# Long convolution over eight cores: stacked scores times a Toeplitz mask, or outer products times Toeplitz rows

### Which function is being tuned?

```python
def _L0_xattn_ref(k, v, q, ssm_kernel, D, head_dim):      # k = v = ctx, q = layernorm(x)
    kv = jnp.einsum('bhil,bhjl->bijhl', k_, v_)
    kv_f = jnp.fft.rfft(kv, n=fft_size)
    kernel_f = jnp.fft.rfft(ssm_kernel, n=fft_size)
    y = jnp.fft.irfft(kv_f * kernel_f, n=fft_size)[..., :L]
    out = y + kv * D[None, None, None, :, None]
    out = jnp.einsum('bijhl,bhil->bjhl', out, q_)
...
x = x + _L0_xattn_ref(ctx_2048, ctx_2048, _layernorm(x, axis=-1), L0_xattn_ssm_kernel, L0_xattn_D, 8)
x = x + _L0_ffn_ref(_layernorm(x, axis=-1), ...)          # 16 experts, two picked per token, and 2 shared ones
x = x + _L1_xattn_ref(_layernorm(x, axis=-1), ctx_2048, mask, mask, Wq, bq, Wk, bk, Wv, bv)
x = x + _L1_ffn_ref(_layernorm(x, axis=-1), W_fc, W_proj) # ternary weights
```

### Which lines change?

The convolution is computed in the order of the reference. With ctx turned (positions on the partitions) the outer products of each head, 64 per batch row, are made by broadcast multiplies, four calls on VectorE for the first 8 heads and four on GpSimd for the others. TensorE multiplies them in f32 with the Toeplitz rows, 128 + 256 columns per head. The normalised x is spread over the same 128 rows by matmuls with 0/1 matrices of 32 rows, copied to SBUF by ScalarE, and multiplied in by VectorE; matmuls of 64 rows sum over i and put the heads back in place. D is applied on its own, with one f32 matmul and two VectorE operations. The bf16 split of ctx and of x, its trip through DRAM, the stacking of queries, `vz` and the diagonals of the mask are gone. x and ctx_t are loaded first, x's norm stands ahead of three of VectorE's four outer products, and the later loads are reordered: `pick_q` and the ternary weights behind the convolution, w_fc and w_proj being put over `tmat` and `kv`. The roundings of the ternary weights stand two experts later. The matmuls that keep TensorE busy at the start take the identity instead of `pick_q`, and the twelve before the second turn are replaced by the value projections.

```diff
+CONV_HEADS = tuple(4 * q + 2 * half + e for half in range(2) for q in range(4) for e in range(2))
+CONV_PAIRS = H // 2
+HALF_PAIRS = CONV_PAIRS // 2
+CONV_BANK = (0, 1, 7, 0, 1, 0, 1, 0)
+SPREAD_BANK = 2
+D_BANK = 2
+SUM_WIDTH = 3 * HD + HD + 3 * HD
...
+    front = sb("front", [P, H * L + KB * H * B * HD * HD])
+    tmat = front[:, 0:H * L].rearrange("p (h l) -> p h l", h=H)
+    kv = front[:, H * L:].rearrange("p (k h b c) -> p k h b c", k=KB, h=H, b=B)
+    work = sb("work", [P, H, L])
+    probs = work[:, :, :].rearrange("p (n e) t -> p n (e t)", e=2)
+    sum_cols = sb("sum_cols", [P, SUM_WIDTH])
+    in_tile = sb("in_tile", [P, 32])
+    pick_row = sb("pick_row", [P, 32, HD])
+    head_of = sb("head_of", [P, H])
+    head_d = sb("head_d", [P, H])
+    spread_d = sb("spread_d", [P, H, HD])
...
+    def conv_outer(eng, half, k, b, done):
+        cols = ctx_t[:, KB * b + k, H * HD // 2 * half:H * HD // 2 * (half + 1)]
+        n = HALF_PAIRS * 2
+        rows = cols.rearrange("p (n i o) -> p n i o", i=HD, o=1).broadcast_to([P, n, HD, HD])
+        others = cols.rearrange("p (n o j) -> p n o j", o=1, j=HD).broadcast_to([P, n, HD, HD])
+        eng.tensor_tensor(kv[:, k, n * half:n * (half + 1), b, :].rearrange("p n (i j) -> p n i j", i=HD), rows, others, ALU.mult).then_inc(done, 1)
...
-            sp.dma_start(ctx[:, :].rearrange("p (b l) -> p b l", b=B), a["ctx"].rearrange("b p l -> p b l")).then_inc(ctx_in, DMA)
             sp.dma_start(x_all[:, :, :], a["x"].rearrange("b p l -> p b l")).then_inc(x_in, DMA)
-            sp.dma_start(pick_q[:, :, :, :].bitcast(U16), a["pick_q"]).then_inc(pick_in, DMA)
+            sp.dma_start(ctx_t[:, :, :], a["ctx_t"]).then_inc(ctx_t_in, DMA)
             def toeplitz_load(c):
                 hs = slice(TH * c, TH * c + TH)
-                sp.dma_start(tmat[:, hs, P:TW], a["toeplitz"][:, hs, :]).then_inc(toep_in[c], DMA)
+                sp.dma_start(tmat[:, hs, :], a["toeplitz"][:, hs, :]).then_inc(toep_in[c], DMA)
+            toeplitz_load(0)
             sp.dma_start(dcol[:, :], bass.AP(a["D"].tensor, 0, [[0, P], [1, H]])).then_inc(d_in, DMA)
-            toeplitz_load(0)
-            sp.dma_start(ctx_t[:, :, :], a["ctx_t"]).then_inc(ctx_t_in, DMA)
+            toeplitz_load(1)
+            sp.dma_start(ctx[:, :].rearrange("p (b l) -> p b l", b=B), a["ctx"].rearrange("b p l -> p b l")).then_inc(ctx_in, DMA)
+            toeplitz_load(2)
+            toeplitz_load(3)
             sp.dma_start(mrow[:, :], a["mask"]).then_inc(mrow_in, DMA)
             for dst, src in ((wqkv[:, :, :], "wqkv_t"), (bqk[:, :], "bqk"), (mask_col[:, :, :], "mask_col")):
                 sp.dma_start(dst, a[src]).then_inc(kv_in, DMA)
             sp.dma_start(bv[:, :], a["bv"].rearrange("(o c) -> o c", o=1)).then_inc(kv_in, DMA)
...
             def weights_load(j):
                 if j >= WR:
                     sp.wait_ge(used, j - WR + 1)
                 sp.dma_start(w_raw[:, j % WR, :], a["experts"][:, j, :]).then_inc(w_in[j % WR], DMA)
-            for j in range(WR):
-                weights_load(j)
+            weights_load(0)
+            weights_load(1)
             for dst, src in ((wa[:, :, :], "wa"), (bcol[:, :, :], "bcol"), (b2[CT:CT + NE, :], "b2")):
                 sp.dma_start(dst, a[src]).then_inc(small_in, DMA)
+            sp.dma_start(mask_all[:, :], bass.AP(a["mask"].tensor, 0, [[0, P], [1, BL]])).then_inc(mask_in, DMA)
+            for j in range(2, WR):
+                weights_load(j)
+            sp.wait_ge(convolved, CONV_PAIRS)
+            sp.dma_start(t_raw[:, 0, :].rearrange("p (n d) -> p n d", d=L), a["w_fc"]).then_inc(t_in, DMA)
+            sp.dma_start(t_raw[:, 1, :].rearrange("p (n h) -> p n h", h=HID), a["w_proj"]).then_inc(t_in, DMA)
+            sp.dma_start(pick_q[:, :, :, :].bitcast(U16), a["pick_q"]).then_inc(pick_in, DMA)
...
             nc.gpsimd.memset(ident[:, :], 0.0).then_inc(ident_zero, 1)
             pool.wait_ge(ident_zero, 1)
             nc.gpsimd.affine_select(out=ident[:, :], in_=ident[:, :], compare_op=ALU.not_equal, fill=1.0,
                                     base=0, pattern=[[-1, P]], channel_multiplier=1).then_inc(ident_ok, 1)
+            pool.wait_ge(ident_ok, 1)
+            nc.gpsimd.tensor_copy(identb[:, :], ident[:, :]).then_inc(identb_ok, 1)
+            for n in range(2):
+                nc.gpsimd.tensor_copy(identb_twice[:, P * n:P * n + P], ident[:, :]).then_inc(identb_ok, 1)
+            nc.gpsimd.memset(sum_cols[:, :], 0.0).then_inc(sum_clear, 1)
...
+            pool.wait_ge(vo_clear, 5)
+            nc.gpsimd.memset(qs[MAX_AT:P].rearrange("p a l -> p (a l)").bitcast(U32), 0).then_inc(cleared, 1)
+            pool.wait_ge(cleared, 1)
+            pool.wait_ge(ctx_t_in, DMA)
+            pool.wait_ge(xn_ok, 2)
+            for k in range(KB):
+                for b in range(B):
+                    conv_outer(nc.gpsimd, 1, k, b, kv2_ok)
...
             for b in range(B):
                 norm_root(act, 0, b)
...
+            for m in range(CONV_PAIRS):
+                act.wait_ge(spread, m + 1)
+                nc.scalar.copy(work[:, 2 * m:2 * m + 2, :], bank[:, SPREAD_BANK + m % HALF_PAIRS, :].rearrange("p (e l) -> p e l", e=2)).then_inc(spread_ok, 1)
+            for j in range(3):
+                weights_high(j)
             act.wait_ge(kv_in, 4 * DMA)
             act.wait_ge(kv_done, 1)
...
+            nc.scalar.activation(qkf[:, :], bank[:, KEY_BANK, :], ACT.Identity, bias=bqk[:, 1:2]).then_inc(k_biased, 1)
+            act.wait_ge(small_in, 3 * DMA)
+            nc.scalar.copy(wa_high[:, :, :], wa[:, :, :]).then_inc(wa_ok, 1)
+            nc.scalar.mul(wqkv[:, 0, :], wqkv[:, 0, :], SCALE).then_inc(wq_scaled, 1)
+            nc.scalar.mul(bqk[:, 0:1], bqk[:, 0:1], SCALE).then_inc(wq_scaled, 1)
+            for b in range(B):
+                norm_root(act, 1, b)
+                act.wait_ge(x_turned, b + 1)
+                nc.scalar.copy(x_high[:, :, P * b:P * b + P], turned_at(6, b)).then_inc(x_high_ok, 1)
+            act.wait_ge(logged, 1)
+            nc.scalar.copy(lgt[:, :], bank[0:E, 4, 0:T]).then_inc(lgt_ok, 1)
+            for j in range(3, WS):
                 weights_high(j)
...
-            dve.wait_ge(k_high, 1)
-            nc.vector.tensor_tensor(rest[:, 1, :], ctx[:, :], kpart[:, 0, :], ALU.subtract).then_inc(k_rest, 1)
+            dve.wait_ge(ident_ok, 1)
+            nc.vector.tensor_reduce(in_tile[:, :], ident[:, :].rearrange("p (q c) -> p c q", q=4), AX_X, ALU.add).then_inc(row_ok, 1)
+            dve.wait_ge(sum_clear, 1)
+            by_slot = ident[:, :].rearrange("p (n c) -> p c n", c=HD)
+            nc.vector.tensor_reduce(sum_cols[:, 3 * HD:4 * HD], by_slot, AX_X, ALU.add).then_inc(sum_ok, 1)
+            nc.vector.tensor_reduce(head_of[:, :], ident[:, :].rearrange("p (n c) -> p n c", c=HD), AX_X, ALU.add).then_inc(head_ok, 1)
+            dve.wait_ge(row_ok, 1)
+            nc.vector.tensor_copy(pick_row[:, :, :], in_tile[:, :].rearrange("p (c o) -> p c o", o=1).broadcast_to([P, 32, HD])).then_inc(row_ok, 1)
+            nc.vector.memset(kz[:, 1].rearrange("p a l -> p (a l)").bitcast(U32), 0).then_inc(kz_clear, 1)
             dve.wait_ge(x_in, DMA)
             for b in range(B):
                 norm_stats(0, b)
                 norm_mean(dve, 0, b)
+            dve.wait_ge(ctx_t_in, DMA)
+            conv_outer(nc.vector, 0, 0, 0, kv_ok)
             for b in range(B):
                 norm_apply(dve, 0, b)
...
+            conv_outer(nc.vector, 0, 0, 1, kv_ok)
+            for b in range(B):
+                conv_outer(nc.vector, 0, 1, b, kv_ok)
+            def conv_scale(m):
+                dve.wait_ge(spread_ok, m + 1)
+                dve.wait_ge(convolved, m + 1)
+                nc.vector.tensor_tensor(work[:, 2 * m:2 * m + 2, :], bank[:, CONV_BANK[m], :].rearrange("p (e l) -> p e l", e=2),
+                                        work[:, 2 * m:2 * m + 2, :], ALU.mult).then_inc(z_ok, 1)
             dve.wait_ge(d_in, DMA)
...
+            dve.wait_ge(head_ok, 1)
+            nc.vector.tensor_tensor(head_d[:, :], head_of[:, :], dcol[:, :], ALU.mult).then_inc(head_ok, 1)
+            conv_scale(0)
+            dve.wait_ge(head_ok, 2)
+            nc.vector.tensor_copy(spread_d[:, :, :], head_d[:, :].rearrange("p (h o) -> p h o", o=1).broadcast_to([P, H, HD])).then_inc(head_ok, 1)
+            conv_scale(1)
+            dve.wait_ge(ctx_in, DMA)
+            dve.wait_ge(xn_ok, 2)
+            nc.vector.tensor_tensor(rest[:, 0, :], xn[:, :, :].rearrange("p b l -> p (b l)"), ctx[:, :], ALU.mult).then_inc(d_in_ok, 1)
+            for m in range(2, 5):
+                conv_scale(m)
             dve.wait_ge(count_ok, 1)
             dve.wait_ge(cw_clear, 1)
             nc.vector.tensor_copy(countf[:, :], count[:, :]).then_inc(count_ok, 1)
             nc.vector.memset(cw[:, :, CT + E:CT + NE], 1.0).then_inc(cw_clear, 1)
-            def conv_add(b):
```

(150 more changed lines are left out.)

220 lines of the change are left out of this document (37 added, 183 removed).

### Where does the old version spend its time?

How to read it: one execution, slowest core, us unless ns; L and a number is a source line. 1 busy time by engine, 2 the same in 40 slices (tenths; PEclk the granted TensorE clock), 3 DMA queues, 4 the chain that set the end, 5 groups by cost and what they waited for, 6 DMA issues and landing times.

```text
span 175.3 us, 3774 instructions; the slowest of 8 cores (173.0 to 175.3 us)
## 1 busy us (share of the span) xinstructions
PE 135.5 (77%) x1006; PEld 90.6 (52%) x1009; DVE 121.8 (70%) x241; ACT 93.5 (53%) x192; POOL 79.1 (45%) x120
## 2 busy tenths in 40 slices
PE   0069500799967999999987986899889999698862
PEld 0025200466523899899976753556434433447751
DVE  4477000597985465499999996679967798794982
ACT  0712830035302797697744214355796899884850
POOL 5198870025502037389999497013332260010650
PEclk9999965589999999999999999789999999999997
DMA  4886655961009525556671210000000000000001
GB/s 120 191 264 131 183 142 172 370 205 45 0 15 365 157 44 158 166 149 169 163 233 29 82 64 21 0 0 4 0 0 6 2 2 4 0 0 4 0 2 60
DMA packets 8867, 16.30 MB, mean 93 GB/s; under 512 B 1472, under 2 KB 5711, under 8 KB 8399
## 3 DMA queue, kind: packets, MB, share of 16 engines
q1 hardware_dynamic: 8847, 16.06, 30.8%
HBM read 14.99 MB, written 1.06 MB: 92 GB/s over the span
## 4 chain that ended last, share of the span: by engine, by line
PE 57%; DMA 12%; DVE 9%; ACT 9%; issue 8%; SPq 3%; DVEq 1%; POOL 1%; ACTq 0%; POOLq 0%
PE bank L1177 13%; DMA kz<-conv_k_dram 8%; PE bank L1212 7%; PE bank L1278 5%; PE bank L1263 4%; PE bank L1303 4%; PE bank L1108 3%; PE bank L1325 3%; DVE tmat L938 2%; PE bank L1082 2%; ACT work L723 2%; DMA ctx<-in_ctx 2%; PE bank L1126 2%; DMA conv_k_dram<-kpart 2%; SPq L304 2%
## 5 line engine op out<-in xcount | busy, mean ns | idle before, releaser
L491 POOL TENSOR_TENSOR w_low<-w_raw,w_high 128x512 fp32r<-128x512 f32 x18 | 23.0, 1283 | 16.7 <-ACT w_high L567 16.5
L825 DVE TENSOR_TENSOR work<-bank,tmat 128x768 f32<-128x768 f32 x16 | 14.6, 949 | 16.0 <-PE bank L1109 14.8
L989 DVE TENSOR_REDUCE mx<-bank 128x2 f32<-128x512 f32 x32 | 21.0, 688 | 6.1 <-PE bank L1278 5.9
L1177 PE MATMUL bank<-x_high,w_high 128*128 128x256 f32 x72 | 22.5, 313 | 2.3 <-DVE y L869 2.1
L1082 PE MATMUL bank<-pick_q 128*128 128x512 bf16 x50 | 12.9, 409 | 10.5 <-DMA pick_q<-in_pick_q 10.3
L1177 PE MATMUL bank<-x_low,w_high 128*128 128x256 f32 x72 | 20.1, 279 | 0.0
L1177 PE MATMUL bank<-x_high,w_low 128*128 128x256 f32 x72 | 20.1, 279 | 0.0
L1212 PE MATMUL bank<-w_raw,y 128*128 128x256 f32 x72 | 18.3, 380 | 0.7 <-DVE x_all L879 0.7
L723 ACT ACTIVATE work<-bank 128x512 f32<-128x512 f32 x32 | 17.2, 601 | 2.2 <-PE bank L1303 1.7
L1108 PE MATMUL bank<-qs,kz 96*128 96x256 bf16 x32 | 8.1, 318 | 12.0 <-DMA kz<-conv_k_dram 11.8
L1177 PEld LDWEIGHTS bank<-x_high,w_high 128*128 128x128 f32 x72 | 13.5, 188 | 4.6 <-issue 4.3
(11 more groups left out here) (187 smaller groups left out, 327.5 us busy)
## 6 DMA issues: line engine op xcount, KB each, us to landing
w_raw<-in_experts SPq DMA_DIRECT2D x18, 384.0 KB, 3.4
tmat<-in_toeplitz SPq DMA_DIRECT2D x4, 512.0 KB, 11.4
tmat<-in_w_fc SPq DMA_DIRECT2D x1, 1024.0 KB, 4.7
tmat<-in_w_proj SPq DMA_DIRECT2D x1, 1024.0 KB, 7.7
pick_q<-in_pick_q SPq DMA_DIRECT2D x1, 576.0 KB, 8.1
conv_k_dram<-kpart SPq DMA_DIRECT2D x3, 128.0 KB, 3.0
kz<-conv_k_dram SPq DMA_DIRECT2D x2, 192.0 KB
att_k_dram<-kpart SPq DMA_DIRECT2D x3, 128.0 KB, 3.2
```

What stands on the lines that cost most here:

```text
L491: nc.gpsimd.tensor_tensor(w_low[:, s, :], w_raw[:, j % WR, 0:WU], w_high[:, s, :].bitcast(F32), ALU.subtract).then_inc(w_low_ok, 1)
L825: nc.vector.tensor_tensor(pm[:, g % RING, :, :], bank[:, s:s + 2, 0:TW], tmat[:, 2 * n:2 * n + 2, :], ALU.mult).then_inc(masked, 1)
L989: nc.vector.tensor_reduce(mx[:, u, i % KB, :, i // KB], bank[:, g % 3, :].rearrange("p (e s) -> p e s", e=2), AX_X, ALU.max).then_inc(redu ...
L1177: mm = nc.tensor.matmul(o, w[:, j % WS, c], xs[:, k, :], start=(k == 0 and n == 0), stop=(k == KB - 1 and n == 2))
```

### What were the times without the change?

| what | value |
|---|---|
| times of three runs | 176.78, 182.44 and 182.97 us |
| the profiled execution | 176.78 us, span 175.3 us on its slowest core |
| spans of the 8 cores | 173.0 to 175.3 us |
| busy share of the span | PE 77%, DVE 70%, ACT 53%, POOL 45% |
| chain that ended last, by engine | PE 57%, DMA 12%, DVE 9%, ACT 9%, issue 8% |
| longest DMA piece of that chain | kz<-conv_k_dram, 8% |
| DMA traffic | 16.30 MB, mean 93 GB/s |

### What happened to the run time?

New time over old: 0.9739, so faster.

| what | before | after |
|---|---|---|
| median of twelve runs | 182.58 us (176.78 to 185.62) | 175.8 us (172.41 to 180.11) |
| ratio after to before | | 0.9739, 95% interval 0.9674 to 0.9803 |
| profiled execution | 176.78 us, span 175.3 us | 172.41 us, span 170.6 us |
| first matmul of the experts | 56.85 us | 46.40 us |
| busy share, PE, DVE, ACT, POOL | 77%, 70%, 53%, 45% | 81%, 69%, 52%, 45% |

The kernel became 2.6% faster, 4 to 5 us. That it became faster is clear of the noise; that it is more than 2% is not quite, as the interval reaches to 0.9803.

A forecast was written before the change was run, and what follows sets the result against it. The convolution's preparation bound the old kernel; with TensorE the new bound until 32 to 34 us and a 7 to 8 us tail, experts start near 41 instead of 56.85, 1 to 2 us given back: 162.5 us from 176.8, range 158 to 169.

The forecast's parts named there:

- What bounds the front: Ahead of the experts: convolution's preparation, with a 13.73 us DRAM return, bound the old kernel; TensorE bounds the new until 32 to 34.
- the sum: Forecast's added terms up to the experts: outer products, heads, spreading and summing, D, half clock, tail; experts start near 41 us.
- The small tiles: Convolution's spreading and summing: 64 matmuls of 256 columns in small tiles run side by side, adding 4 to 5 us.
- The rival: Small spreading matmuls run serially at half clock, some 27 us; experts near 66 us, kernel 186; chance of slower 0.03.
- The outer products ready at 13 us: VectorE at the front: clears, picks and first norm to about 9 us, four outer products and waits to about 13.
- The term of 0.69 us a call: VectorE's outer products: each of the four calls of 512 columns takes 0.69 us.
- The clock of the first heads: TensorE after the idle start: about 5 us at half clock add 2 to 3 us.
- The tail of 7 to 8 us: Last product to experts: 5.4 us before, 7 to 8 with two additions, statistics and value projections in series.
- One to two us given back: GpSimd's mask split and low weight parts, ScalarE's value copies before the first gelu, later ternary steps may return 1 to 2 us.
- That the ternary steps cost by ScalarE's load: Ternary steps two experts later, named with ScalarE's value copies and GpSimd's work among costs of 1 to 2 us together.

### Why the prediction had the direction right and the size wrong

The forecast was 162.5 us, with 158 to 169 as its range: 16 us earlier at the experts' start and 1 to 2 us given back. Measured were a ratio of 0.974 to the kernel before (0.967 to 0.980), some 172.8 us: on the profiled cores 10.4 us earlier at that start and 5.7 us given back behind it, by the mean of the eight cores 11.1 and 6.4.

**The main cause of what was measured.** The kernel is faster because the keys' way through DRAM, a 13.73 us piece of the chain, and the stacking and masking behind it are gone: the experts' first matmul stands at 46.40 instead of 56.85 us. This is read from the two traces; no run took single parts of the new convolution out. It is faster by 4 to 5 us only, because 5.7 us are lost again behind that point, and the largest part of these was pinned down by runs. The change also makes the ternary weights two experts later, so that GpSimd's four products with their scales, 1.9 us each, run into the third norm. With that shift alone undone the kernel took 168.7 us, ratio 0.953 (0.948 to 0.958); with the value projections moved as well, 166.6 us, ratio 0.941, against 170.9 us with only the projections moved.

**What bounds the front.** That the DRAM trip bound the kernel before and that TensorE would bound the new convolution was right in the main. The trace has no DMA piece on that stretch of the chain, TensorE was busy for 18.2 of the 20 us from 15 to 35 us, and the heads cost 0.65 us each at full clock (0.22 for 128 columns and 0.43 for 256) and 1.28 at half. From the outer products' end to the last product it took 19.6 us, where the sum had 19 to 21. It was not TensorE alone: toward the end, from 29.5 to 32.2 us, the chain stands on VectorE.

**The small tiles.** That spreading and summing would run side by side was right: 16 f32 matmuls of 256 columns took 1.1 to 1.2 us each time. The rival, one after the other at half clock with 186 us, did not come; its sum held only the 32 spreading matmuls and not the 32 of the summing.

**The outer products ready at 13 us.** They were ready at 15.0 us. The term of 0.69 us a call, taken from a call that ran while GpSimd was idle, was mis-sized: three of VectorE's four took 3.6 us in all, while GpSimd made its own. When GpSimd waited, they took 0.69 us each and the first f32 matmul moved from 15.1 to 13.4 us. Two other rows look the same, though no run took them apart: the copy that makes the 0/1 picks, 256 columns, took 1.79 us while GpSimd cleared a buffer until 5.57, and ended at 5.72, and a cast of 16 columns at 29.64 us took 1.25 us beside GpSimd's low weight parts.

**The clock of the first heads.** Two to three us of half clock were in the sum, and it was so: 15 to 20 us at 0.51, behind almost 9 us without a matmul. With TensorE kept busy from 9 us the clock was 1.00, the spreading began 2.3 us earlier, and the kernel took 171.2 us.

**The tail of 7 to 8 us.** It was 11.8 us, from the last product's end at 34.6 to 46.4, and this is the largest miss ahead of the experts. The sum put 1.6 to 2.6 us on top of the old tail of 5.4 us, for the additions, the statistics and the value projections together. The eight matmuls of the projections alone took 4.9 us, and 3.1 us where the clock had not fallen. They stood between the two turns, and the clock fell to half under them: the second turn waited until 44.4 us, though its norm was ready at 41.0. Moved ahead of the first turn, where TensorE idles, they started the experts 2.4 us earlier and the kernel took 170.9 us; left in place, with TensorE kept busy before, they cost 0.4 instead of 0.7 us a matmul and the kernel took 170.8 us. The change had replaced twelve such filling matmuls of the kernel before, whose clock was 1.00 from 50 to 62 us.

**One to two us given back.** It was 5.7 (6.4 by the mean of the cores). The forecast had named the ternary steps two experts later and ScalarE's value copies as costs, and had them much too small.

- The first experts lost 1.8 us, on all eight cores. The first gelu's table load starts 3.44 us after the experts' first matmul, where it started 1.65 us after it, and an expert's cast of 0.61 us and four value copies of 1.10 us in all now stand ahead of it on ScalarE. The clock has a part in it, as the copy of the logits ahead of these starts 1.53 instead of 0.96 us after that matmul, with TensorE at 0.50 from 46 to 49 us. No run moved either.
- The third norm lost 2.0: its two applications on VectorE took 1.54 and 1.72 us instead of 0.41, each ending 0.14 or 0.15 us after one of GpSimd's products ended, and with the ternary work put back they took 0.41 again.
- The later experts lost 0.7 to 0.9, and the attention behind the norm 1.2 to 1.7. With the ternary work put back the means of the eight cores fell by 0.8 us in the experts and by 1.0 in the attention; where the projections were moved in both kernels, by 0.8 and 1.5. In the attention the clock goes with it: in that second pair it fell behind the norm to between 0.50 and 0.62 on every core with the late ternary work, and stayed at 1.00 on seven of eight without it. In the kernel before, the four cores whose clock fell there took 65.0 to 65.5 us from the queries to the end, the other four 64.2 to 64.6.

**That the ternary steps cost by ScalarE's load.** This stays open. TensorE did wait near 70 us for ScalarE's outputs, behind the roundings, and with the ternary work put back that wait was gone. But VectorE was busy for 3.7 to 4.0 of every 4 us from 76 to 96 us in both and took up most of the slack, and the 0.8 us left are not assigned to an engine.

**The steps that failed.** Two terms of the sum were far too small. The tail between the convolution and the experts was put at 7 to 8 us and took 11.8, because the value projections stood between the turns, longer than the sum had them and at half clock. The give-back behind the experts' start was put at 1 to 2 us, with the rest of the kernel keeping its length, and was 5.7. What the forecast did not have is the mechanism of its largest part: GpSimd's products, moved in time, hold up the third norm on VectorE for 2.0 us, and the clock behind that norm is lower. Undoing the shift gave 4.1 us. The outer products, 2 us late, are the third and smaller miss. With both of the late costs taken out the kernel took 166.6 us, inside the range; the front's two remaining terms, 1.1 and 1.5 us when taken out alone, were not tried on top of that.

### What carries over to other kernels?

When a stretch is shortened, follow every engine's work that was planned by step number and look at what it now runs beside: here moving the ternary work two experts later, with GpSimd's products running into a norm of two short VectorE instructions, took about 4 us of a 10 us gain. Take a VectorE duration from a row in which GpSimd was as busy as it will be, or move one of the two. Put independent matmuls where TensorE would otherwise idle before a chain of short dependent steps, and not between those steps: they pay twice, by their own length off the path and by the clock behind them.

### What did the runs show of the hardware?

VectorE and GpSimd can hold each other up by whole instructions. These are single instructions of the changed kernel during the outer products (timeline, start us, us):

```profile
11.62 1.34 POOL L344 TENSOR_TENSOR front<-ctx_t 128x512 f32<-128x512 f32 x1 [3.38 <-DVE xn L335]
```

```profile
11.99 1.53 DVE L344 TENSOR_TENSOR front<-ctx_t 128x512 f32<-128x512 f32 x1
...
12.93 1.48 POOL L344 TENSOR_TENSOR front<-ctx_t 128x512 f32<-128x512 f32 x1
```

```profile
13.44 1.52 DVE L344 TENSOR_TENSOR front<-ctx_t 128x512 f32<-128x512 f32 x1
...
14.38 1.48 POOL L344 TENSOR_TENSOR front<-ctx_t 128x512 f32<-128x512 f32 x1
```

```profile
14.88 1.01 DVE L781 TENSOR_TENSOR head_d<-head_of,dcol 128x16 f32<-128x16 f32 x1
```

VectorE's ends at 13.52, 14.96 and 15.89 us stand 0.56, 0.55 and 0.03 us behind GpSimd's at 12.96, 14.41 and 15.86. The two engines seem to take turns, so that the delay is up to the rest of GpSimd's instruction and not a share of VectorE's own length: a product of 16 columns took 1.01 us, and a norm's application of 256 columns 1.54 and 1.72 instead of 0.41, each ending 0.14 or 0.15 us behind an instruction of GpSimd. The Trainium skill, GPSIMD Engine Reference, section "Key points", says that GpSimd shares its SBUF interfaces with VectorE, with contention for VectorE instructions that have two SBUF inputs or run in a two-port mode. The outer products, with two SBUF inputs, agree with it (0.69 against 1.53 us). The norm's application has one SBUF tensor besides its per-partition scalars, and no run here shows in which mode it ran.

Not every instruction of VectorE is held up. The statistics of the same norm took 0.37 us each with GpSimd's products running (96.60 to 104.10 us), and 0.43 us at 36.6 us with GpSimd idle. A product of 512 columns with one input in PSUM took 0.69 us beside GpSimd's low weight parts, and 0.69 us at 33.9 us with GpSimd idle:

```profile
97.94 0.74 DVE L934 BATCH_NORM_STATS2 stat<-x_all 128x6 f32<-128x256 f32 x2
```

```profile
29.03 0.69 DVE L776 TENSOR_TENSOR work<-bank,work 128x512 f32<-128x512 f32 x1 [3.28 <-PE bank L1070]
```

```profile
28.36 3.73 POOL L505 TENSOR_TENSOR w_low<-w_raw,w_high 128x512 fp32r<-128x512 f32 x3 [2.77 <-ACT w_high L581]
```

TensorE's clock fell behind stretches in which the engine had been mostly idle: it was 0.51 from 15 to 20 us, behind almost 9 us without a matmul, and 0.56 from 40 to 43 us, behind 3 us with 0.81 us of work. With the first of these stretches filled it was 1.00 from 15 to 20 us, with the second filled 0.85 from 40 to 45. The Trainium skill, TensorE: Matmul & The Clock Gate, section "What's actually happening", describes a gate that passes half or all of the clock's pulses by how busy the engine has recently been; the two levels agree with the 0.72 and 0.42 us that a matmul of the value projections took at 0.50 and at 1.00.
